# Mask-maximum rows folded through a DRAM scratch on SyncE, and three loads moved in its queue

## The chip, the cores and the metric

One core of a Trainium2 chip. The time is device microseconds of one execution of the whole kernel; lower is better. The engines are TensorE (PE), VectorE (DVE), ScalarE (ACT), GpSimd (POOL) and SyncE (SP). SP computes nothing here: it is the queue from which almost all direct transfers are issued, one after the other, each behind the semaphore waits that stand ahead of it.

## The reference

One decoder layer on 64 sequences of 128 tokens with 128 channels: self-attention (16 heads of 8 channels), cross-attention onto 77 context tokens, and a mixture of 8 experts, of which each token takes 2.

```python
x = x + _L0_attn_ref(_layernorm(x), Wq, Wk, Wv, Wff, bff)      # softmax(q k^T / sqrt(128)) v
x = x + _L0_xattn_ref(_layernorm(x), ctx, ctx, mask, ...)      # softmax(q k^T / sqrt(8)) v, masked
x = x + _L0_ffn_ref(_layernorm(x), Wp, sim_matrix, ...)        # top 2 of 8, gelu(x W1 + b1) W2 + b2
```

## The kernel before

The 64 sequences are 16 blocks (NB) of NS = 4. Every engine runs the same hand-written program `body(t, par)` for t from -3 to 17. In each t there are two phases of 19 steps (`STEPS`, the step is u):

- phase X: PE makes the self-attention scores of block t (`sc_a`, "s") beside the scores of block t+1, of which DVE takes the row maxima (`sc_m`, "m");
- phase Y: the same for cross-attention: "c" of block t-2 beside the maxima "cm" of block t-1.

All else (norms, projections, gate, the loads) is hung on single steps u of the two phases.

The scores are exact to float32 although they are made of bfloat16: q and k are split in three bfloat16 parts (`parts_q`, `parts_k`, `parts_cq`, `parts_ck`), and six products of parts stand under each other in the contraction. For that SP writes the parts to a DRAM scratch (`dump`, `stk_q` and so on) and reads them back with the heads side by side (`stack` into `qkbig`, `stack_cross` into `cbig`), six transfers per operand. The maxima too are an operand: POOL splits them in three (`shares`), PE transposes them (`maxima_T`), ACT evacuates them to `parts_m` (48 rows of 512), and `fold` moves them into three more rows under q, so that `sc_a` comes out with the maximum subtracted. `parts_m` is one buffer for "m" and "cm". In the kernel before, `fold` of "m" is six transfers on SP (L426), straight from `parts_m` to one row of `qkbig` each, behind the stacks of q and k; `fold` of "cm" is three transfers on ACT's own queue (L831), at step u = 8 of phase X (u = 6 in the last two).

The order of SP's queue in one body, before: stacks of ck and cq for block t-1 (needed at the start of phase Y), the mask mk for t, the store of x3 for t-3, dumps of q and k for t+2, of ck for t, the load of xin for t+3, the stacks of q and k for t+2 (needed at the start of the next phase X), fold of m for t+1 (needed there too), cin and xagain for t+1, dump of cq for t. In the bodies 0, 1 and 2 two stores of spare tiles (`spares`) follow.

PE waits at the start of phase X for `stacked["m"]`, `stacked["q"]` and `stacked["k"]`, at the start of phase Y for `stacked["cm"]`, `stacked["cq"]` and `stacked["ck"]`:

```python
if on_(t):
    pe.wait_ge(drained["v"].sem, drained["v"].val(t))
    pe.wait_ge(stacked["m"].sem, stacked["m"].val(t))
```

Other places that the prediction touches: `first("q")` and `evac(xnT["1"])` on ACT at u = 10 and 8 of phase X; `residual(xres, xagain, ...)` on POOL at the start of body t; `transposes("cT")` on PE at u = 9, which reads cin; `remainder` and `masks` on DVE. After the 16 blocks comes the expert part (39 tiles), which the change doesn't touch.

## Time and profile before

| | |
|---|---|
| median of 3 runs | 1137.98 us (1134.45 to 1140.97) |
| profiled execution | 1140.97 us, span 1139.2 us |
| PE busy | 81% of the span |
| DVE busy | 71% |
| ACT busy | 70% |
| POOL busy | 55% |
| granted TensorE clock | 0.94 |
| DMA | 158.82 MB, mean 139 GB/s |

The profiled execution is the slowest of the three runs, 3.0 us over the median. Busy shares are means over the attention part (to about 700 us), the two bursts and the expert part.

### The profile page before, as it was taken

Reading aid. Unit: us, or ns where it says so; the run is one execution under the profiler, and the core shown is the slowest. Engines: PE = TensorE matmul, PEld = TensorE weight load, DVE = VectorE, ACT = ScalarE, POOL = GpSimd, SP = SyncE. Lnnn points to the kernel's source line nnn. Section 1 sums busy time; section 2 is a strip of 40 time slices with the busy share of each in tenths; the row PEclk is TensorE's granted clock in tenths of the full one; section 3 lists DMA queues with packets and bytes.
Section 4 is the critical chain, followed back from the end, with each engine's and each line's share of the span. In section 5 each row is a group of like instructions: output and inputs, shape, how many; then the busy total and the mean of one; then the engine's idle time right before and its main releaser. Section 6 shows DMA issues by size and latency. Waiting matters only on the chain.

```text
span 1139.2 us, 30403 instructions
## 1 busy us (share of the span) xinstructions
PE 920.3 (81%) x11109; PEld 667.3 (59%) x11109; DVE 803.7 (71%) x2163; ACT 795.4 (70%) x1652; POOL 623.9 (55%) x823
## 2 busy tenths in 40 slices
PE   2447778888998998888998889877889999999900
PEld 1234546666666666656666656655666777787700
DVE  2743666787877877787877776474458888888816
ACT  2124547788778778777877767765778899999900
POOL 2423333466666676576576555555567556666650
PEclk9997779999999999999999989998899999999955
DMA  3245787766765766766766662661324666665329
GB/s 87 57 114 106 146 135 138 165 119 143 163 133 137 165 126 145 148 135 149 152 127 150 143 125 62 150 123 45 91 70 142 183 197 198 189 202 172 103 74 370
DMA packets 107564, 158.82 MB, mean 139 GB/s; under 512 B 16765, under 2 KB 81936, under 8 KB 102808
## 3 DMA queue, kind: packets, MB, share of 16 engines
q1 hardware_dynamic: 94536, 134.28, 51.7%
q0 software_dynamic: 9168, 17.21, 5.1%
q10 hardware_dynamic: 3712, 5.38, 1.3%
q8 instruction: 89, 1.46, 0.6%
q14 instruction: 59, 0.48, 0.2%
HBM read 103.12 MB, written 53.78 MB: 138 GB/s over the span
## 4 chain that ended last, share of the span: by engine, by line
PE 45%; DVE 18%; issue 10%; ACT 7%; POOL 7%; DMA 6%; SPq 5%; ACTq 1%; another core or an unknown queue 0%; POOLq 0%; DVEq 0%
PE pv L1627 6%; PE sc_m L1602 5%; PE wb L1585 4%; DVE negm_m L1099 4%; PE wb L1579 4%; PE wb L1574 4%; PE sc_a L1613 3%; PE pv L1856 2%; PE pv L1849 2%; PE pv L1850 2%; DVE on L1112 2%; DMA big<-y_d 2%; DVE negm_cm L1099 2%; POOL y_d L643 1%; DMA qkbig<-parts_m 1%
## 5 line engine op out<-in xcount | busy, mean ns | idle before, releaser
L857 ACT ACTIVATE probs<-sc_a 77x512 f32<-77x512 f32 (+1 forms) x512 | 301.7, 596 | 114.0 <-PE sc_a L1613 100.5
L643 POOL DMA_INDIRECT y_d<-yo,row x156 | 159.7, 1024 | 104.0 <-issue 41.2
L1099 DVE TENSOR_REDUCE negm_m<-sc_m 128x4 f32<-128x512 f32 x256 | 171.0, 683 | 57.8 <-PE sc_m L1602 52.1
L634 POOL DMA_INDIRECT xs_d<-xrow,slot_i x128 | 134.9, 1054 | 100.4 <-PE sc_a L1613 55.8
L1627 PE MATMUL pv<-probs,big 128*32 128x128 f32 x4096 | 172.0, 289 | 0.6 <-issue 0.6
L1099 DVE TENSOR_REDUCE negm_cm<-sc_m 128x4 f32<-128x308 f32 x256 | 116.5, 471 | 73.6 <-PE sc_m L1602 55.4
L1602 PE MATMUL sc_m<-qkbig 48*128 48x128 bf16 x1024 | 103.4, 234 | 51.8 <-DMA qkbig<-stk_k 17.0
L1307 DVE TENSOR_TENSOR gl<-g,gh 128x512 fp32r<-128x512 f32 x156 | 106.9, 687 | 41.3 <-ACT g L1002 24.5
L1602 PEld LDWEIGHTS sc_m<-qkbig 48*128 48x128 bf16 x1024 | 60.7, 100 | 121.0 <-issue 76.8
L1627 PEld LDWEIGHTS pv<-probs,big 128*32 128x32 f32 x4096 | 100.4, 112 | 37.8 <-issue 12.5
L1613 PE MATMUL sc_a<-qkbig 51*128 51x128 bf16 x1024 | 103.3, 229 | 8.6 <-ACT probs L857 8.5
L1613 PE MATMUL sc_a<-cbig 128*77 128x128 bf16 x1024 | 101.7, 224 | 3.9 <-issue 3.1
L1602 PE MATMUL sc_m<-cbig 125*128 125x77 bf16 x1024 | 80.1, 202 | 15.4 <-DVE negm_cm L1099 7.9
L1602 PEld LDWEIGHTS sc_m<-cbig 125*128 125x128 bf16 x1024 | 60.4, 100 | 33.2 <-DVE negm_cm L1099 18.3
L1613 PEld LDWEIGHTS sc_a<-cbig 128*77 128x77 bf16 x1024 | 70.1, 119 | 6.7 <-issue 4.2
L1856 PE MATMUL pv<-gl,vh 128*128 128x512 f32 x156 | 65.8, 422 | 4.4 <-DVE gl L1307 2.8
L1613 PEld LDWEIGHTS sc_a<-qkbig 51*128 51x128 bf16 x1024 | 60.2, 98 | 14.5 <-ACT probs L857 13.5
L1849 PE MATMUL pv<-gh,vh 128*128 128x512 f32 x156 | 63.3, 405 | 1.8 <-ACT gh L1002 1.0
L1002 ACT ACTIVATE gh<-sc_m,bias 128x512 fp32r<-128x512 f32 x78 | 54.4, 697 | 13.9 <-issue 13.5
L622 POOL TENSOR_TENSOR parts_q<-rest_q,parts_q 128x512 bf16<-128x512 f32 x16 | 20.0, 1247 | 77.7 <-ACT parts_q L839 77.7
L590 POOL TENSOR_SCALAR lnve<-lnmv 128x4 f32<-128x4 f32 x48 | 14.8, 309 | 85.1 <-DVE lnmv L1078 83.2
L1850 PE MATMUL pv<-gh,vl 128*128 128x512 f32 x156 | 61.4, 394 | 0.0
(214 smaller groups left out, 2326.2 us busy)
## 6 DMA issues: line engine op xcount, KB each, us to landing
wraw<-W_dram SPq DMA_DIRECT2D x39, 516.0 KB
xg<-xs_d SPq DMA_DIRECT2D x39, 260.0 KB
stk_q<-parts_q SPq DMA_DIRECT2D x16, 384.0 KB, 2.5
stk_k<-parts_k SPq DMA_DIRECT2D x16, 384.0 KB
qkbig<-stk_q SPq DMA_DIRECT2D x32, 192.0 KB
qkbig<-stk_k SPq DMA_DIRECT2D x32, 192.0 KB
stk_cq<-parts_cq SPq DMA_DIRECT2D x16, 384.0 KB, 2.7
cbig<-stk_cq SPq DMA_DIRECT2D x32, 192.0 KB
```

The source lines that it names most:

```text
L634: nc.gpsimd.indirect_dma_start(out=xs_d, in_=xrow[b % 2][:, c // 2, c % 2, :], in_offset=None, out_offset=bass.IndirectOffsetOnAxis(ap=slo ...
L643: nc.gpsimd.indirect_dma_start(out=y12_d, in_=yo[i % NY][:, c, :], in_offset=None, bounds_check=2 * B * S - 1, oob_is_err=False, out_offse ...
L857: nc.scalar.activation(probs[e % 4][0:rows], sc_a[e % 2][0:rows], ACT.Exp, scale=scale)\
L1002: nc.scalar.activation(part, h_banks[c], ACT.Gelu, bias=bias[i % NY][:, c:c + 1]).then_inc(g_ok.sem, 1)
L1099: nc.vector.tensor_reduce(out=negm[n][:, s, HG * g + 4 * half:HG * g + 4 * half + 4], in_=sc_m[u % 2][:, 0:4 * cols].rearrange("p (j k) -> ...
L1307: nc.vector.tensor_tensor(out=gl[c], in0=g[c], in1=hi32(gh[c]), op=ALU.subtract).then_inc(gl_ok.sem, 1)
L1602: i = nc.tensor.matmul(sc_m[u % 2][:, j * cols:(j + 1) * cols], qst[rows, slot + j, s * S:(s + 1) * S], kst[rows, slot + j, s * cols:(s + ...
L1613: i = nc.tensor.matmul(sc_a[u % 2][0:cols, j * S:(j + 1) * S], kst[rows, slot + j, s * cols:(s + 1) * cols], qst[rows, slot + j, s * S:(s ...
L1627: i = nc.tensor.matmul(pv[s // 2][VW * c:VW * (c + 1), slot * S:(slot + 1) * S], va[:, HG * s + 4 * half + c, g, :], probs[u % 4][:, c * S ...
L1849: nc.tensor.matmul(o, vh[par][:, w], gh[c], start=(c == 0), stop=False)
L1850: nc.tensor.matmul(o, vl[par][:, w], gh[c], start=False, stop=False)
L1856: nc.tensor.matmul(y_banks[par][:], vh[par][:, c * 128:(c + 1) * 128], gl[c], start=False, stop=(c == FC - 1)).then_inc(w2_done.sem, 1)
```

## The change

`fold` becomes one helper for "m" and "cm", on SP. It writes all of `parts` (48 rows) to a new DRAM scratch `mscr` in one transfer, waits until that has landed, and reads it back in two transfers of three rows. ACT's `fold` and its call go. In SP's body the loads of cin, mk and xagain for block t stand first; then the stacks of cq and ck (in this order, before it was ck and cq), then the fold of cm, then the rest as before, with the fold of m at its old place.

```diff
--- before.py
+++ after.py
@@ -128,6 +128,7 @@
         x3_v = x3_d.rearrange("(n s p) d -> n p s d", s=NS, p=S)
         stk = {"q": dram("stk_q", [3, D, T], BF16), "k": dram("stk_k", [3, D, T], BF16),
                "cq": dram("stk_cq", [3, D, T], BF16), "ck": dram("stk_ck", [3, D, TC], BF16)}
+        mscr = {"m": dram("mscr", [3, H, T], BF16), "cm": dram("cmscr", [3, H, T], BF16)}
         xs_d = dram("xs_d", [SLOTS, DW])
 
 
@@ -273,8 +274,9 @@
         part3 = {n: sem(f"{n}_part3") for n in part1}
         split = {n: sem(f"{n}_split", 4) for n in ("m", "cm")}
         dumped = {n: sem(f"{n}_dumped", 16) for n in ("q", "k", "cq", "ck")}
+        dumped["m"], dumped["cm"] = sem("m_dumped", 16), sem("cm_dumped", 16)
         stacked = {n: sem(f"{n}_stacked", 16 * c) for n, c in
-                   {"q": NG * len(RUNS), "k": NG * len(RUNS), "cq": NG * len(RUNS), "ck": NG * len(RUNS), "m": NG * 3, "cm": 3}.items()}
+                   {"q": NG * len(RUNS), "k": NG * len(RUNS), "cq": NG * len(RUNS), "ck": NG * len(RUNS), "m": NG, "cm": NG}.items()}
         max_f = {n: sem(f"{n}_sc_filled", UNITS) for n in ("m", "cm")}
         max_ok = {n: sem(f"{n}_max_ok", UNITS) for n in ("m", "cm")}
         st_f = {n: sem(f"st_{n}_filled", UNITS) for n in ("s", "c")}
@@ -423,22 +425,30 @@
                         for g in range(NG):
                             sp.dma_start(dst[row:row + DH * left, g * HG:(g + 1) * HG, :], view[g]).then_inc(stacked[n].sem, 16)
 
-                def fold(b, dst):
-
-                    sp.wait_ge(drained["m"].sem, drained["m"].val(b))
+                def fold(n, b, dst):
+
+                    sp.wait_ge(drained[n].sem, drained[n].val(b))
+                    sp.dma_start(mscr[n].rearrange("c h t -> (c h) t"), parts[n][:]).then_inc(dumped[n].sem, 16)
+                    sp.wait_ge(dumped[n].sem, dumped[n].val(b))
+                    view = mscr[n].rearrange("c (g j) t -> g c j t", g=NG)
                     for g in range(NG):
-                        for c in range(3):
-                            row, head = GP * g + KS + c, H * c + HG * g
-                            sp.dma_start(dst[row:row + 1, :, :], parts["m"][head:head + HG, :]).then_inc(stacked["m"].sem, 16)
+                        to = dst[GP * g + KS:GP * g + KM - GP, :, :] if n == "m" else dst[CS:CR, g * HG:(g + 1) * HG, :]
+                        sp.dma_start(to, view[g]).then_inc(stacked[n].sem, 16)
 
                 def body(t, par):
+                    if on_(t):
+                        wait_block(sp, filled["cT"], t - 1)
+                        sp.dma_start(cin[:], ctx_v[t]).then_inc(c_in.sem, 16)
+                        wait_block(sp, mb_ok, t - 1)
+                        sp.dma_start(mk[:], mask_v[t]).then_inc(mk_in.sem, 16)
+                        wait_block(sp, xres_ok, t - 1)
+                        sp.dma_start(xagain[:], x_v[t]).then_inc(xa_in.sem, 16)
                     if on_(t - 1):
-                        for n, dst in (("ck", cks), ("cq", cqs)):
+                        for n, dst in (("cq", cqs), ("ck", cks)):
                             wait_block(sp, st_f["c"], t - 3)
                             stack_cross(n, t - 1, dst[1 - par])
-                    if on_(t):
-                        wait_block(sp, mb_ok, t - 1)
-                        sp.dma_start(mk[:], mask_v[t]).then_inc(mk_in.sem, 16)
+                    if on_(t - 2):
+                        fold("cm", t - 2, cqs[par])
                     if on_(t - 3):
                         sp.wait_ge(drained["y_c"].sem, drained["y_c"].val(t - 3))
                         sp.dma_start(x3_v[t - 3], x3[:]).then_inc(x3_st.sem, 16)
@@ -458,11 +468,7 @@
                             wait_block(sp, st_f["s"], t)
                             stack(n, t + 2, dst[par])
                     if on_(t + 1):
-                        fold(t + 1, qs[1 - par])
-                        wait_block(sp, filled["cT"], t)
-                        sp.dma_start(cin[:], ctx_v[t + 1]).then_inc(c_in.sem, 16)
-                        wait_block(sp, xres_ok, t)
-                        sp.dma_start(xagain[:], x_v[t + 1]).then_inc(xa_in.sem, 16)
+                        fold("m", t + 1, qs[1 - par])
                     if t == NB - 1:
                         load(0)
                         load(1)
@@ -828,12 +834,6 @@
                         i = nc.scalar.activation(p[:, place[n][0], :], src, ACT.Identity, bias=bias[:, 0:1])
                     i.then_inc(part1[n].sem, 1)
 
-                def fold(b, dst):
-
-                    act.wait_ge(drained["cm"].sem, drained["cm"].val(b))
-                    for c in range(3):
-                        act.dma_start(dst[CS + c:CS + c + 1, :, :], parts["cm"][H * c:H * (c + 1), :]).then_inc(stacked["cm"].sem, 16)
-
                 def second(n, b):
                     act.wait_ge(drained[n].sem, drained[n].val(b))
                     nc.scalar.activation(parts[n][:, 1, :], rest[n][:], ACT.Copy).then_inc(part2[n].sem, 1)
@@ -883,8 +883,6 @@
                                                  ACT.Copy).then_inc(drained["cv"].sem, 1)
                         if u == 7 and t < NB and on_(t - 2):
                             evac(parts["cm"][:], "cm", t - 2, 0, rows=3 * H)
-                        if u == (8 if t < NB else 6) and on_(t - 2):
-                            fold(t - 2, cqs[par])
                         if u == 8 and on_(t + 2):
                             evac(xnT["1"][:], "x1T", t + 2, 0)
                         if u == 9 and on_(t):
```

## Rows read from the trace of the kernel before

**Rows 1.** The page, part 1: busy time, share of the span, instructions.
```profile
PE 920.3 (81%) x11109; PEld 667.3 (59%) x11109; DVE 803.7 (71%) x2163; ACT 795.4 (70%) x1652; POOL 623.9 (55%) x823
```

**Rows 2.** Windows, a phase X and a Y: length, PE, PEld, DVE, ACT, POOL, clock, DMA.
```profile
536.55:557.38 20.83, 18.63 (x303) 11.95 (x303) 18.54 (x37) 16.20 (x33) 13.90 (x20) 1.00 0.64 135
557.38:577.82 20.44, 19.10 (x314) 15.14 (x315) 14.31 (x62) 16.59 (x43) 12.74 (x22) 1.00 0.76 161
```

**Rows 3.** Timeline of SP's queue over one block (start, length, line, transfer).
```profile
519.13 2.30 SPq L411 DMA_DIRECT2D qkbig<-stk_q  x6
521.52 2.19 SPq L411 DMA_DIRECT2D qkbig<-stk_k  x6
524.40 4.02 SPq L432 DMA_DIRECT2D qkbig<-parts_m  x6
538.61 0.38 SPq L392 DMA_DIRECT2D stk_cq<-parts_cq  x1
539.09 2.41 SPq L424 DMA_DIRECT2D cbig<-stk_ck  x6
541.60 2.55 SPq L424 DMA_DIRECT2D cbig<-stk_cq  x6
```

**Rows 4.** Timeline of PE: the first scores of phases X, one of Y.
```profile
76.95 0.62 PE L1602 MATMUL sc_m<-qkbig 48*128 48x128 bf16 x8 [10.34 <-DMA qkbig<-parts_m]
117.60 0.62 PE L1602 MATMUL sc_m<-qkbig 48*128 48x128 bf16 x8 [4.16 <-DMA qkbig<-parts_m]
156.43 0.62 PE L1602 MATMUL sc_m<-qkbig 48*128 48x128 bf16 x8 [2.71 <-issue]
178.81 0.30 PE L1602 MATMUL sc_m<-cbig 125*128 125x77 bf16 x4 [1.37 <-DMA cbig<-parts_m]
450.47 0.39 PE L1602 MATMUL sc_m<-qkbig 48*128 48x128 bf16 x4
536.55 0.38 PE L1602 MATMUL sc_m<-qkbig 48*128 48x128 bf16 x4 [1.02 <-issue]
```

**Rows 5.** Windows of 2 us around the drain of the DMA queue, same columns.
```profile
534.00:536.00 2.00, 1.53 (x18) 0.50 (x18) 0.86 (x7) 1.06 (x3) 1.92 (x2) 1.00 0.71 122
536.00:538.00 2.00, 1.45 (x18) 1.10 (x19) 1.68 (x4) 1.01 (x3) 1.49 (x2) 1.00 0.19 59
540.00:542.00 2.00, 2.00 (x34) 1.53 (x34) 2.00 (x4) 1.81 (x5) 2.00 (x3) 1.00 1.03 282
552.00:554.00 2.00, 2.00 (x31) 0.94 (x33) 2.00 (x5) 2.00 (x5) 1.02 (x2) 1.00 0.63 169
554.00:556.00 2.00, 1.59 (x40) 1.02 (x40) 2.00 (x2) 2.00 (x5) 1.84 (x2) 1.00 0.07 20
```

**Rows 6.** DMA issues: count, KB each, median us from issue to landing.
```profile
stk_q<-parts_q SPq DMA_DIRECT2D x16, 384.0 KB, 2.5
xagain<-x_dram SPq DMA_DIRECT2D x16, 256.0 KB
cin<-ctx_dram SPq DMA_DIRECT2D x16, 154.0 KB
mk<-mask_dram SPq DMA_DIRECT2D x16, 154.0 KB
```

**Rows 7.** Timeline of ACT and DVE behind ACT's three issues, steps 8 to 10.
```profile
546.62 1.79 ACTq L835 DMA_DIRECT2D cbig<-parts_m  x3
548.74 0.60 ACT L819 ACTIVATE xnT<-wb 128x512 f32<-128x512 f32 x1 [1.67 <-issue]
550.94 0.69 DVE L1099 TENSOR_REDUCE negm_m<-sc_m 128x4 f32<-128x512 f32 x1 [0.77 <-PE sc_m L1602]
461.26 2.85 ACTq L835 DMA_DIRECT2D cbig<-parts_m  x3
```

**Rows 8.** Timeline of POOL and PE: who reads the moved loads.
```profile
539.80 1.27 POOL L617 TENSOR_TENSOR xres<-xagain,bff_b 128x512 f32<-128x512 f32 x1
547.63 0.48 PE L1574 MATMUL wb<-ident,cin 77*128 77x77 f32 x4
```

## The prediction

> **What bounds the kernel now.** I read the page first: over the whole span PE is the busiest engine at 81%, DVE and ACT have some 70% [rows 1]. No engine is full, so the next view is the windows over one block, that is one phase X and one phase Y [rows 2]. A block takes 41.3 us there. In X, PE is busy for 18.6 and DVE for 18.5 of 20.8 us; in Y, PE for 19.1 of 20.4. The DMA engines are busy 64% and 76%. So two things run neck and neck: the engines' work, and a chain of transfers. The timeline of SP's queue shows that chain [rows 3]: behind the end of phase X the stacks of q and k are issued from 519.13 to 523.71, then the fold of m from 524.40 to 528.42. PE starts the next phase X at 536.55, after 1.02 us of idling which the trace puts on no engine [rows 4], and the DMA share falls from 0.71 to 0.19 at just that time [rows 5]. The start of phase X is thus released when SP's queue has drained, and the last thing in it that PE waits for is the fold of m. The first two starts name it outright: 10.34 and 4.16 us for qkbig<-parts_m [rows 4]. Of the 15 phases X that need a fold of m, eight begin with PE idle, from 0.06 us up; the others, like that at 450.47, do not wait, and there the engines end last. The start of phase Y hangs in the same way on the fold of cm and the cross stacks; only at 178.81 does PE wait for it, 1.37 us. In the later blocks the queue has drained by 554 to 556 and phase Y starts at 557.38 [rows 2, 5].
>
> **The fold of m.** Removed: six small transfers straight behind the stacks, issued in 4.02 us [rows 3], all of it while the queue was still full. Added: one dump to DRAM behind the same stacks, SP's wait for it, and two transfers that can be issued only then. The dump can't land before the stacks ahead of it have drained, so the second hop is bare: two issues at 2.30/6 = 0.38 us each [rows 3], and 2.5 us from an issue to its landing, as the nearest transfer between SBUF and DRAM that finds the queue nearly empty [rows 6]. That is 0.38 + 2.5 = 2.9 us. Against it stands that one small transfer and not six trails the stacks. No row prices that: nothing at least, and at most the last window of high share, 2.0 us [rows 5]. I take 1.1 us, the middle. So the release of phase X comes 1.8 us later, with bounds of 0.9 and 2.9.
>
> The Trainium skill ("DMA: Bandwidth & Descriptors", Anatomy of one DMA) gives about 2.0 us as the fixed cost of one DMA, most of it the receipt of the write; the trace's 2.5 us is the same thing with 384 KB of data in it [rows 6]. By that figure the bounce would cost some 0.5 us less in each of 15 blocks, an estimate of 7 us less in all.
>
> **The fold of cm.** Removed from ACT: three issues, 1.79 us, once 2.85 [rows 7]. Behind them ACT's evacuation of xnT stood 1.67 us late, from which the projection of q follows, and DVE then idled 0.77 us for PE. DVE is the engine with least room in phase X (2.3 us of 20.8), so I take 0.6 us as what a phase X gets shorter, with bounds of 0 and 1.5. Added: the same bounce as above, 1.8 us, at the end of the cross stacks. While SP waits for the dump, the store of x3 and the dump of q are queued behind it; the stacks of q wait for the dump of k too, which POOL makes ready only 1.3 us after phase X has ended, so that wait is hidden by POOL's work unless the dump lands after the phase's end.
>
> **The three loads ahead.** They are 154 + 154 + 256 = 564 KB [rows 6]. Before, cin and xagain came behind the fold of m and mk behind the cross stacks, so they delayed nothing. Now they stand ahead of the cross stacks. At the best rate shown, 282 GB/s [rows 5], they hold the queue for 2.0 us, at 141 GB/s for 4.0. They are read in pieces of 512 bytes, so I take 3.5. Their issues cost nothing: SP used to issue the stacks of ck in the time in which the dump of cq lands, and issues the loads there now. POOL read xagain at 539.80 and PE cin at 547.63 [rows 8]; issued at about 539.5, xagain lands some 4 us later. POOL's residual then waits so long, behind it the copies and scatters of the expert rows, but nobody needs those before the norm of x3 in phase Y. cin has 8 us. The new order of cq and ck alone costs nothing: PE waits for both.
>
> **The start of phase Y, later blocks.** The queue drains 3.5 + 1.8 = 5.3 us later. It had 3.4 us to spare (554 against 557.38), so 1.9 us are uncovered. But the cross stacks count from the dump of cq, which follows the end of phase Y and not the start of X; as X starts later by its own wait, and is 0.6 shorter, some 1 us of it is covered. What is left, under 1 us, does not lengthen the block: the next release, the fold of m, counts from the end of phase X and is now later than the engines' end of phase Y by more than that.
>
> **The sum.** Later blocks, 11 of them: 1.8 for the bounce, less 0.6 of slack on average at the start of X (eight of 15 starts have none, the rest some 1.2, my guess within 0 and 2), less 0.6 for ACT: 0.6 each, 6 us. The first two starts of X wait already, have no fold of cm: 1.8 each, 3.6 us. In bodies 1 to 3 the stores of spare tiles fill the queue too, and phase Y starts when it has drained (178.81 [rows 4]): there the 5.3 us stand bare, less 1.8 by which X starts later anyhow, so 3.5 us, of which I take 3.2 for the shorter phase X; 9.6 us. The expert part gains and loses nothing. In all 6 + 3.6 + 9.6 = 19 us. Against the profiled execution, 1140.97 us (span 1139.2, 1.8 around it), that makes 1160; that execution is 3.0 above the median, so against the median I predict 1157 us. With all bounds low (bounce 0.9, loads 2.0) it is 1.8 + 6 + 0 = 8, so 1146; with all high (bounce 2.9, loads 4.0, ACT gives nothing) 5.8 + 3 x 4.0 + 11 x 2.3 = 43, so 1181. That is the forecast's own range.
>
> **Rivals.**
> - *Faster: ACT's issues decide.* If phase X shortens by the full 0.77 us that DVE idled, and the bounce costs no more than the slack that it meets (bounce 0.9 or less, slack over 1), the 14 phases with a fold give 14 x 0.8 = 11 us: 1127 us. For it: PE, DVE and ACT all show idling behind the three issues [rows 7]. Against it: eight of 15 starts of X have no slack at all. It decides where the bounce is under 0.8 us.
> - *No change.* Bounce 1.2 and ACT's gain 0.8 cancel, and the cross stacks keep their cover also in the first bodies: 1138 us, within 5. For it: seven starts of X are bound by the engines.
> - *SP as the bound.* SP's wait for the dump of cm ends after phase X in every block, so the dumps and stacks of q and k, hence the next release, slip by the uncovered 1.9 us as well. Then each of the 11 later blocks costs 0.6 + 1.9 = 2.5, 28 us instead of 6: 1179 us. For it: 5.3 us against 3.4 of room. Against it: POOL is late too.
> - *The change of loads is hidden everywhere* (the first bodies cost 1.8 and no more): 1138 + 6 + 9 = 1153, inside the forecast.
>
> **How the numbers follow.** The forecast has 0.54, SP as the bound 0.14, no change 0.17, faster 0.15. A measurement tells 0.5% (5.7 us) from no change. Slower by more than that: 0.54 + 0.14, with 0.02 taken off for the forecast's low edge, and as much added to no change: 0.66, 0.19, 0.15. The range for 8 in 10 goes from 1130 (part of the faster case) to 1180.
>
> **What the profile after would show.** Right: no issue of ACT's in phase X and no idling ahead of xnT; two transfers of mscr to qkbig some 0.1 us after the dump's landing; PE idle ahead of most phases X by 1 to 2 us; PE idle ahead of phase Y for 3 to 5 us in bodies 1 to 3, and little later; POOL waiting for xagain. Wrong: starts of X without idling (the bounce is hidden), phases X shorter by over 0.8 us, phases Y that wait in every block (SP as the bound), or a changed expert part.

## The result, and the profile after

The changed kernel takes 1190.13 us (median of 4 runs, 1180.97 to 1193.39), the kernel before 1139.47 us on the same chip (4 runs, 1134.45 to 1143.74): 1.0433 times as long, with a 95% interval of 1.0358 to 1.0509. That is 51 us. The forecast was 1157 us, 19 more than before: right in the direction, out of its range (1130 to 1180) in the time. The profiled execution took 1183.4 us, 42.4 more than that of before.

The page, part 1 (after [rows 1]) and the first line of part 4, the chain that ended last:

```profile
PE 925.3 (78%) x11109; PEld 683.2 (58%) x11109; DVE 797.5 (67%) x2163; ACT 795.6 (67%) x1652; POOL 619.4 (52%) x823
PE 45%; DMA 13%; DVE 12%; issue 11%; POOL 7%; ACT 6%; SPq 5%; POOLq 0%; DVEq 0%; ACTq 0%; another core or an unknown queue 0%
```

No engine has more work by over 1%. The time is waiting, and phases that take longer at a lower clock. Both show in the second view, windows over one phase X, one phase Y, and the first 3.6 us of that Y and its rest (columns as in [rows 2]):

```profile
529.49:552.45 22.96, 18.61 (x306) 11.98 (x303) 19.48 (x37) 17.62 (x36) 10.71 (x16) 1.00 0.59 121
552.45:577.00 24.55, 20.61 (x315) 16.64 (x316) 15.14 (x63) 17.36 (x44) 18.05 (x26) 0.93 0.60 139
552.45:556.00 3.55, 3.55 (x33) 3.43 (x34) 2.38 (x7) 1.25 (x4) 3.39 (x4) 0.52 0.13 42
556.00:577.00 21.00, 17.07 (x286) 13.21 (x284) 12.77 (x58) 16.11 (x41) 14.66 (x23) 1.00 0.68 155
```

Phase X was 20.83 and phase Y 20.44 us long there [rows 2]. The third row shows that Y begins at a granted clock of 0.52, the lower of TensorE's two levels. The timeline of PE, the first scores of phases X (qkbig) and Y (cbig), beside [rows 4]:

```profile
116.06 0.62 PE L1600 MATMUL sc_m<-qkbig 48*128 48x128 bf16 x8 [5.38 <-DMA qkbig<-mscr]
155.66 0.62 PE L1600 MATMUL sc_m<-qkbig 48*128 48x128 bf16 x8 [4.27 <-issue]
179.72 0.42 PE L1600 MATMUL sc_m<-cbig 125*128 125x77 bf16 x4 [3.69 <-DMA cbig<-cmscr]
227.95 0.30 PE L1600 MATMUL sc_m<-cbig 125*128 125x77 bf16 x4 [3.95 <-DMA cbig<-cmscr]
507.96 0.30 PE L1600 MATMUL sc_m<-cbig 125*128 125x77 bf16 x4 [2.79 <-DMA cbig<-cmscr]
552.45 0.30 PE L1600 MATMUL sc_m<-cbig 125*128 125x77 bf16 x4 [2.26 <-DMA cbig<-cmscr]
577.00 0.38 PE L1600 MATMUL sc_m<-qkbig 48*128 48x128 bf16 x4 [2.33 <-issue]
```

PE now waits ahead of phase Y in nearly every block, and where the trace names the wait it is the second hop of the fold of cm. Of before, one start of Y alone waited more than 0.4 us [rows 4]; the others do not wait, or look like this one, in which DVE ends the wait and no transfer:

```profile
557.38 0.32 PE L1602 MATMUL sc_m<-cbig 125*128 125x77 bf16 x4 [0.27 <-DVE negm_m L1099]
```

The landings say it more plainly. In the changed kernel 10 of the eleven later phases Y start within 0.25 us of the landing of the fold of cm, in the kernel before none does. SP's queue over the block of the windows, beside [rows 3]:

```profile
532.49 0.39 SPq L394 DMA_DIRECT2D stk_cq<-parts_cq  x1
532.92 0.43 SPq L441 DMA_DIRECT2D cin<-ctx_dram  x1
533.39 0.56 SPq L443 DMA_DIRECT2D mk<-mask_dram  x1
534.00 0.55 SPq L445 DMA_DIRECT2D xagain<-x_dram  x1
535.28 2.63 SPq L426 DMA_DIRECT2D cbig<-stk_cq  x6
538.00 3.06 SPq L426 DMA_DIRECT2D cbig<-stk_ck  x6
541.11 0.31 SPq L431 DMA_DIRECT2D cmscr<-parts_m  x1
549.17 0.55 SPq L436 DMA_DIRECT2D cbig<-cmscr  x2
549.76 0.38 SPq L454 DMA_DIRECT2D x_d<-x  x1
554.90 0.38 SPq L394 DMA_DIRECT2D stk_q<-parts_q  x1
```

The dump of cm, issued at 541.11, lands behind the stacks at 548.94; SP issues the second hop 0.23 us later, it lands at 552.26, and phase Y starts at 552.45. From the dump of cq to the start of Y one transfer leads to the next, 20 us in all.

Where the 42 us of the profiled execution lie: the phase X that begins at 156.43 before begins 0.8 us earlier after, the next (198.0) 2.2 us later, that at 663.88 is 44.6 later, that at 706.7 47.5 later, and the expert part gives some 5 us back. So the start costs 2 us and each of the eleven blocks between some 3.85.

The table has means over the eleven later blocks of each profiled execution, in us (the first of them is the first phase X that starts after 190 us; "landing" and "room" take every phase X that starts between 190 and 680 us, which are eleven or twelve). "Landing" is the time from the issue of the dump of cq to the landing of the last piece of the fold of cm, "room" what is left from there to the start of Y (0.2 us where the landing itself releases Y), "half clock" the time at a granted clock under 0.9 per block. All kernels are explained in the next section.

| kernel | ratio to before (95%) | block | PE idle ahead of Y | ahead of X | landing | room | half clock |
|---|---|---|---|---|---|---|---|
| before | | 42.4 | 0.25 | 0.22 | 16.7 | 2.06 | 0.9 |
| after | 1.043 (1.036 to 1.051) | 46.2 | 2.14 | 0.45 | 21.0 | 0.38 | 5.3 |
| a1, fold of m bounced | 1.013 (1.005 to 1.021) | 43.2 | 0.22 | 0.68 | 17.0 | 2.40 | 2.2 |
| a2, fold of cm bounced | 1.015 (1.006 to 1.025) | 44.0 | 1.04 | 0.16 | 18.9 | 0.53 | 3.1 |
| a3, loads ahead | 1.014 (1.006 to 1.022) | 43.3 | 0.34 | 0.48 | 17.5 | 2.02 | 1.9 |
| a4, cm on SP, direct | 1.001 (0.998 to 1.005) | 42.3 | 0.33 | 0.00 | 16.2 | 2.28 | 1.2 |
| b1, loads back | 1.035 (1.026 to 1.043) | 45.6 | 2.52 | 0.00 | 20.5 | 0.22 | 4.7 |
| b2, both folds direct | 1.015 (1.009 to 1.022) | 43.6 | 0.47 | 0.30 | 18.4 | 1.25 | 2.8 |
| b3, PE kept busy | 1.047 (1.038 to 1.057) | 45.8 | 0.46 | 0.62 | 20.4 | 1.11 | 2.5 |
| c1, xagain alone ahead | 1.004 (1.001 to 1.008) | 42.6 | 0.26 | 0.07 | 17.5 | 1.54 | 1.2 |
| c2, cin and mk ahead | 1.002 (0.998 to 1.006) | 42.6 | 0.34 | 0.02 | 17.1 | 1.54 | 1.2 |
| c3, a3 with POOL later | 1.011 (1.007 to 1.014) | 42.3 | 0.35 | 0.15 | 17.7 | 1.06 | 0.9 |
| c4, after with POOL later | 1.043 (1.036 to 1.049) | 45.8 | 2.54 | 0.02 | 20.6 | 0.38 | 4.7 |
| c5, fold of m earlier | 0.996 (0.993 to 0.999) | 41.9 | 0.15 | 0.16 | 17.0 | 1.56 | 0.3 |
| d1, cm direct | 1.032 (1.026 to 1.038) | 44.6 | 0.43 | 1.66 | 18.3 | 2.64 | 4.3 |
| d2, m direct | 1.042 (1.037 to 1.048) | 46.7 | 2.94 | 0.00 | 21.0 | 0.23 | 5.9 |
| d3, b1 in the old order | 1.016 (1.009 to 1.023) | 43.5 | 1.07 | 0.38 | 18.9 | 0.47 | 1.6 |
| d4, c5 with xin earlier | 1.002 (0.999 to 1.006) | 42.4 | 0.24 | 0.03 | 17.2 | 1.34 | 1.2 |
| e1, after in the old order | 1.043 (1.035 to 1.052) | 44.7 | 1.64 | 0.51 | 20.0 | 0.41 | 4.3 |
| e2, new order alone | 1.006 (1.003 to 1.009) | 43.3 | 0.25 | 0.37 | 18.3 | 1.14 | 2.5 |

The ratio is the measure; the other columns come from one execution each and say where the time lies. They can be off by more than some tenths: e1 has the ratio of the changed kernel and a block that is 1.5 us shorter. Read the column "landing" against "PE idle ahead of Y": up to 18.4 us PE hardly waits (0.5 at most), at 18.9 for 1.0, at 20 for 1.6, from 20.4 on for 2.1 to 2.9 (b3 fills its wait with work). The second table counts, of eleven starts each, those that come within 0.25 us of the landing that they need: for Y that of the fold of cm, for X that of the last piece of m or k. The last column is the mean time from that last landing to the start of X.

| kernel | starts of Y at the landing | starts of X at the landing | room ahead of X |
|---|---|---|---|
| before | 0 | 4 | 0.87 |
| a1, m bounced | 0 | 9 | 0.24 |
| a2, cm bounced | 8 | 1 | 2.24 |
| a3, loads ahead | 2 | 4 | 1.12 |
| d3, both bounced | 10 | 6 | 1.03 |
| d1, after with cm direct | 2 | 8 | 0.37 |
| d2, after with m direct | 9 | 0 | 3.28 |
| b1, after with loads back | 10 | 0 | 2.55 |
| after | 10 | 3 | 1.64 |

### The profile page after: what moved, and what is told of

Same layout as the page of the kernel before. It is cut to its first block, busy times and chain, and to the rows that moved or that the text cites. A ratio compares the mean times of both kernels' runs of the same rounds, so it can differ in the third digit from the quotient of the medians.

```text
span 1181.6 us, 30355 instructions
## 1 busy us (share of the span) xinstructions
PE 925.3 (78%) x11109; PEld 683.2 (58%) x11109; DVE 797.5 (67%) x2163; ACT 795.6 (67%) x1652; POOL 619.4 (52%) x823
## 3 DMA queue, kind: packets, MB, share of 16 engines
q8 instruction: 89, 1.46, 0.6%
## 4 chain that ended last, share of the span: by engine, by line
PE 45%; DMA 13%; DVE 12%; issue 11%; POOL 7%; ACT 6%; SPq 5%; POOLq 0%; DVEq 0%; ACTq 0%; another core or an unknown queue 0%
PE pv L1625 6%; PE sc_m L1600 6%; DMA cmscr<-parts_m 6%; PE wb L1583 4%; PE sc_a L1611 4%; PE wb L1577 4%; PE wb L1572 3%; PE pv L1847 2%; PE pv L1854 2%; PE pv L1848 2%; DMA cbig<-cmscr 2%; PE wb L1660 2%; DMA big<-y_d 2%; DVE negm_m L1097 2%; DMA mscr<-parts_m 2%
## 5 line engine op out<-in xcount | busy, mean ns | idle before, releaser
L649 POOL DMA_INDIRECT y_d<-yo,row x156 | 161.7, 1037 | 95.5 <-issue 42.3
L640 POOL DMA_INDIRECT xs_d<-xrow,slot_i x128 | 139.5, 1090 | 116.0 <-PE sc_a L1611 75.0
L1600 PE MATMUL sc_m<-qkbig 48*128 48x128 bf16 x1024 | 102.6, 233 | 60.3 <-DMA qkbig<-mscr 17.7
L1600 PE MATMUL sc_m<-cbig 125*128 125x77 bf16 x1024 | 85.7, 211 | 49.6 <-DMA cbig<-cmscr 27.9
L1611 PE MATMUL sc_a<-cbig 128*77 128x128 bf16 x1024 | 106.4, 231 | 2.8 <-ACT probs L857 2.0
L1600 PEld LDWEIGHTS sc_m<-cbig 125*128 125x128 bf16 x1024 | 66.9, 106 | 66.7 <-issue 46.5
L623 POOL TENSOR_TENSOR xres<-xagain,bff_b 128x512 f32<-128x512 f32 x16 | 20.5, 1283 | 117.9 <-DMA xagain<-x_dram 117.9
L1611 PEld LDWEIGHTS sc_a<-cbig 128*77 128x77 bf16 x1024 | 74.1, 125 | 5.6 <-ACT probs L857 4.3
```

What stands on the lines that cost most here:

```text
L640: nc.gpsimd.indirect_dma_start(out=xs_d, in_=xrow[b % 2][:, c // 2, c % 2, :], in_offset=None, out_offset=bass.IndirectOffsetOnAxis(ap=slo ...
L649: nc.gpsimd.indirect_dma_start(out=y12_d, in_=yo[i % NY][:, c, :], in_offset=None, bounds_check=2 * B * S - 1, oob_is_err=False, out_offse ...
L1600: i = nc.tensor.matmul(sc_m[u % 2][:, j * cols:(j + 1) * cols], qst[rows, slot + j, s * S:(s + 1) * S], kst[rows, slot + j, s * cols:(s + ...
L1611: i = nc.tensor.matmul(sc_a[u % 2][0:cols, j * S:(j + 1) * S], kst[rows, slot + j, s * cols:(s + 1) * cols], qst[rows, slot + j, s * S:(s ...
```

## The experiments

The kernels a1 to a4, c1 to c3, c5, d4 and e2 are made from the kernel before, the others (b1 to b3, c4, d1 to d3 and e1) from the one after. Each diff is cut to its core; the functions that it calls are those of the kernel before or of the change.

### One part alone

**a1, the fold of m through DRAM.**

```diff
-                        fold(t + 1, qs[1 - par])
+                        fold("m", t + 1, qs[1 - par])
```

> The kernel before with the fold of m alone through the DRAM scratch (on SP, at its old place); the fold of cm stays on ACT's queue, the loads stay where they were. Theory A (the loss sits at the start of phase Y, where PE waits for the fold of cm, and in the clock that follows the idling): phases X start some 1 to 2 us later where they waited before, the whole is 0.5 to 1.5% slower, 1145 to 1157 us, a small part of the 51 us. Rival B (the bounce of m is the loss): 1170 us or more. By the prediction's price, 1.8 us for each of 15 starts less slack: 1157 us.

The landing of m trails that of the stack of k by 3.06 us (mean) in place of 1.38: the bounce costs 1.7 us in the chain, the forecast's 1.8. In time it costs 1.3%, 15 us. PE's idling ahead of X grows by 0.46 us only, but nine of eleven phases X now start 0.2 us behind the landing of m, before four [second table]. Such a start:

```profile
453.83 0.55 SPq L436 DMA_DIRECT2D qkbig<-mscr  x2
456.61 0.38 PE L1606 MATMUL sc_m<-qkbig 48*128 48x128 bf16 x4 [1.03 <-issue]
```

The last piece lands at 456.41. A landing 1.7 us later that takes 0.6 us of room with it (0.24 for 0.87) leaves 1.1 us, and the block is 0.9 us longer.

**a2, the fold of cm on SP through DRAM.**

```diff
+                    if on_(t - 2):
+                        fold_cm("cm", t - 2, cqs[par])
...
-                        if u == (8 if t < NB else 6) and on_(t - 2):
-                            fold(t - 2, cqs[par])
```

> The kernel before with the fold of cm alone on SP through the scratch, behind the cross stacks and the mask; m is folded directly, the loads of cin and xagain stay behind it. Theory A: the dump of cm lands at the end of the cross stacks, 14.5 us after the dump of cq is issued, its return 3 us later, 17.5 us; phase Y starts 18 to 19.6 us after it, so it is only just covered: within 1% of before, and ACT's 1.8 us of issues are gone, 1130 to 1150 us. Rival C (SP standing in its wait delays the dumps and stacks of q and k): 1160 us or more.

The landing is 2.2 us later, as much as the room of 2.06, and PE begins to wait ahead of Y for 1.04 us on average: eight of eleven phases Y start at the landing. It costs 1.5%, 1158 us, more than the expectation's 1150 and just short of the 1160 of its rival. That rival, SP as the bound, is told apart by the queue: SP's wait for the dump should hold back what is queued behind it. The dump of k follows the end of phase X by 1.62 us on average, in the kernel before by 1.51. It is not held back. SP's queue in one block:

```profile
559.84 0.31 SPq L439 DMA_DIRECT2D cmscr<-parts_m  x1
566.36 0.56 SPq L444 DMA_DIRECT2D cbig<-cmscr  x2
566.97 0.38 SPq L458 DMA_DIRECT2D x_d<-x  x1
568.14 0.38 SPq L394 DMA_DIRECT2D stk_q<-parts_q  x1
```

The queue is free again 0.8 us before it has the dump of q to issue.

**a3, the three loads ahead.**

```diff
                 def body(t, par):
+                    if on_(t):
...
+                        sp.dma_start(cin[:], ctx_v[t]).then_inc(c_in.sem, 16)
...
+                        sp.dma_start(mk[:], mask_v[t]).then_inc(mk_in.sem, 16)
...
+                        sp.dma_start(xagain[:], x_v[t]).then_inc(xa_in.sem, 16)
```

> The kernel before with only cin, mk and xagain loaded at the head of SP's body. Both folds stay direct, the order of ck and cq too. Theory A: the cross stacks drain 3 to 4 us later, 17.5 to 18 us after the dump of cq, and phase Y starts up to 1 us late in the later blocks, more in bodies 1 to 3: 1140 to 1155 us. Rival D (POOL's wait for xagain delays what hangs on POOL): 1165 us or more, with phases X longer inside, not at their ends.

The last cross stack lands 2.35 us later after the dump of cq (16.81 for 14.46), but the direct fold of cm lands 1.56 sooner behind it, so the landing of cm moves by 0.8 only. It costs 1.4%. The dump of k now follows phase X by 2.77 us, before by 1.51: POOL is late.

**a4, the fold of cm on SP, direct.**

```diff
+                        sp.dma_start(dst[CS + c:CS + c + 1, :, :], parts["cm"][H * c:H * (c + 1), :]).then_inc(stacked["cm"].sem, 16)
...
-                        act.dma_start(dst[CS + c:CS + c + 1, :, :], parts["cm"][H * c:H * (c + 1), :]).then_inc(stacked["cm"].sem, 16)
```

> The kernel before with ACT's three issues of the fold of cm made by SP instead, behind the cross stacks and the mask, still straight from SBUF to SBUF. It prices what ACT gets back. If ACT's issues held phase X up by 0.6 us a block: 1130 us (0.7% faster); by nothing: 1138 us. If the three rows, now at the tail of SP's own ring, come later than on ACT's: up to 1145 us.

ACT has lost its three issues and nothing comes of it, 1.0011 (0.9975 to 1.0047). PE and ACT in one block, beside [rows 7]:

```profile
463.34 0.63 PE L1574 MATMUL wb<-ident,xn 128*128 128x128 f32 x4 [0.48 <-ACT parts_m L827]
464.00 0.60 ACT L827 ACTIVATE xnT<-wb 128x512 f32<-128x512 f32 x1 [0.33 <-PE wb L1574]
```

The evacuation of xnT comes 0.33 us after ACT is free, in place of 1.67, and it is PE now that it waited for. The own time of phase X is 21.43 us, before 21.41: ACT's 1.79 us of issues were covered.

### The change less one part

**b1, the loads back in their old places.**

```diff
-                        sp.dma_start(cin[:], ctx_v[t]).then_inc(c_in.sem, 16)
...
+                        sp.dma_start(cin[:], ctx_v[t + 1]).then_inc(c_in.sem, 16)
```

> The changed kernel with cin, mk and xagain loaded where the kernel before loads them (mk behind the cross stacks, cin and xagain behind the fold of m). The folds go through the scratch, ck and cq in the new order. Theory A (the start of phase Y, later by loads plus bounce): the queue ahead of the fold of cm is 3 to 4 us shorter, phase Y waits seldom, PE's clock stays up: two thirds or more of the 51 us come back, 1145 to 1158 us. If the bounces are the loss: 1170 us or more.

3.5%: four fifths of the loss are still there, with PE waiting for 2.5 us ahead of Y. The expectation was that two thirds would come back. So the loads aren't the loss. What is left are the two bounces, 1.3 and 1.5%, and the new order of cq and ck, which is measured last (e2).

```profile
449.62 0.42 PE L1600 MATMUL sc_m<-cbig 125*128 125x77 bf16 x4 [2.38 <-issue]
471.68 0.39 PE L1600 MATMUL sc_m<-qkbig 48*128 48x128 bf16 x4
```

**b2, both folds direct on SP, the rest as changed.**

```diff
-                        fold("cm", t - 2, cqs[par])
+                        fold_cm(t - 2, cqs[par])
...
-                        fold("m", t + 1, qs[1 - par])
+                        fold(t + 1, qs[1 - par])
```

> The changed kernel with both folds straight from SBUF to SBUF on SP (six and three transfers), the loads and the order of cq and ck as in the change. Theory A: the return trip of 3 us goes from the end of the cross stacks, phase Y waits some 0 to 1 us: most of the loss comes back, 1140 to 1155 us. If the loads ahead are the loss by themselves (cross stacks late, or POOL late): 1165 us or more.

Loads and order alone: 1.5%. The two bounces on top of them cost 2.8% more, the larger part of the loss.

**b3, PE kept busy over the wait for cm.** It adds 40 matmuls whose result the next scores overwrite.

```diff
                         pe.wait_ge(drained["cv"].sem, drained["cv"].val(t - 2))
+                        for k in range(FILL):
+                            nc.tensor.matmul(sc_m[0][:, 128 * (k % 4):128 * (k % 4 + 1)], ones[:], identb[:], start=True, stop=True)
                         pe.wait_ge(stacked["cm"].sem, stacked["cm"].val(t - 2))
```

> The changed kernel with 40 matmuls of 128 columns on constants ahead of PE's wait for the fold of cm at the start of every phase Y; their result is overwritten by the scores that follow. They take some 2.2 us, as long as the wait that PE now idles in. Theory A with the clock as its second half: no idling of PE over 2 us is left at the start of Y, the granted clock stays at 1.00 in phase Y where it is now 0.87 to 0.93, and a phase Y is 1 to 1.5 us shorter: 1172 to 1182 us. If the clock falls for another reason: 1190 us or more, with the same stretches of half clock.

The window over a phase Y, columns as in [rows 2], shows the full clock back:

```profile
553.20:574.40 21.20, 19.10 (x318) 15.13 (x316) 14.56 (x63) 16.43 (x42) 14.60 (x23) 1.00 0.66 158
```

The half clock in Y falls from 3.2 to 0.8 us, Y's own time (from its first score to PE's last work in it) from 21.81 to 21.27 us, and the time of the kernel doesn't, against the expectation: 1.047 (1.038 to 1.057) for 1.043 (1.036 to 1.051) of after. So most of the half clock in Y follows from the wait. But the run does not show that the clock costs nothing. The 40 matmuls take 2.41 us in every block, whether the wait is that long or not, and in eight of the eleven blocks they still ran when the fold of cm had landed: from the landing to the start of Y there are 1.11 us, in the changed kernel 0.38. What Y gained behind its start, the filler took ahead of it. A gain of up to some 0.8% lies inside the intervals besides.

### POOL, and an earlier fold

**c1, xagain alone ahead, and c2, cin and mk alone ahead.** Both are a3 with one part of its diff.

> The kernel before with only the load of xagain moved to the head of SP's body; cin and mk stay. The loads together cost 1.4%. Theory D (POOL stands still until xagain has landed, then has all its work of phase X before it, and makes the last parts of q and k late): nearly all of it comes from xagain, 1.0 to 1.5% slower, and POOL idles some 4 to 6 us ahead of xres. Rival E (564 KB more ahead of the cross stacks): xagain is 256 of the 564 KB, 0.6%.

> The kernel before with only cin and mk at the head of SP's body, xagain at its old place. Theory D: no engine waits for these two early in phase X, within 0.5% of before. Rival E (bytes ahead of the cross stacks, 308 of 564 KB): 0.8% slower.

0.4% and 0.2%, of which only the first can be told from nothing, and hardly. Together they cost 1.4%. The landing of cm doesn't tell why: it is at 17.5 us in a3 as in c1. What differs is the dump of k, which follows phase X by 1.34 and 1.31 us in c1 and c2 and by 2.77 in a3.

**c3 and c4, POOL's residual moved behind the shares of m**, in a3 and in the changed kernel. In the changed kernel POOL stands still for xagain, for 4.0 to 10.7 us in the later blocks; one line of its timeline, of a long one:

```profile
543.49 1.26 POOL L623 TENSOR_TENSOR xres<-xagain,bff_b 128x512 f32<-128x512 f32 x1 [9.77 <-DMA xagain<-x_dram]
```

```diff
-                    if on_(t):
-                        wait_block(pool, drained["y_s"], t - 1)
-                        pool.wait_ge(xa_in.sem, xa_in.val(t))
-                        residual(xres, xagain, bff_b, xres_ok)
...
                         shares("m", t + 1)
+                    if on_(t):
...
+                        residual(xres, xagain, bff_b, xres_ok)
```

> The kernel with the three loads at the head (a3_loads_first), and in POOL's order the residual that reads xagain moved from the start of the body to behind the last parts of k and the split of the maxima. The transfers are the same, only POOL no longer waits early. Theory D: the 1.4% go, within 0.4% of before. Rival E: 1.4% stay.

> The changed kernel with POOL's residual that reads xagain moved behind the last parts of k and the split of the maxima. If POOL's standstill adds to the two bounces as the single runs suggest (1.3, 1.5 and 1.4% against 4.3% together): 1.2 to 1.6% come back, 2.8 to 3.1% slower than before. If the queue's length is what the loads cost: 4.3% stay.

In both, POOL is no longer late: the dump of k follows phase X by 1.27 and 1.46 us. In a3's place it may give a little (1.011 for 1.014, the intervals overlap), in the changed kernel none that could be told (1.043 for 1.043). POOL's standstill isn't the loss.

**c5, the fold of m between the halves of the stack of k**, in the kernel before.

```diff
-                        for n, dst in (("q", qs), ("k", ks)):
-                            wait_block(sp, st_f["s"], t)
-                            stack(n, t + 2, dst[par])
+                        wait_block(sp, st_f["s"], t)
+                        stack("q", t + 2, qs[par])
+                        stack("k", t + 2, ks[par], (0,))
                     if on_(t + 1):
                         fold(t + 1, qs[1 - par])
+                    if on_(t + 2):
+                        stack("k", t + 2, ks[par], (1,))
```

> The kernel before with the fold of m issued between the two halves of the stack of k instead of behind them. The trace of before has m landing 1.4 us after k, and PE waiting for it at half of the starts of phase X. If the last landing sets the start: the mean wait shrinks by up to 1 us a block, 0.3 to 1% faster, 1128 to 1136 us. If the drain of the ring sets it whatever stands last: within 0.3%.

0.9957 (0.9928 to 0.9987): the only kernel that beats the one before, by 5 us. What PE waits for at the start of X is issued three transfers sooner, and it lands 2.3 us ahead of the stack of k in place of 1.4 us behind it. SP's queue:

```profile
516.94 1.04 SPq L411 DMA_DIRECT2D qkbig<-stk_k  x3
520.01 4.01 SPq L432 DMA_DIRECT2D qkbig<-parts_m  x6
524.06 1.21 SPq L411 DMA_DIRECT2D qkbig<-stk_k  x3
```

### Taking the changed kernel apart by pairs

**d1, cm direct on SP, m bounced, loads and order as changed.** Its edit is the first half of b2's.

> The changed kernel with only the fold of cm taken back to direct transfers (on SP); m still goes through the scratch, the loads and the order of cq and ck are the change's. If the start of phase Y is where the change's loss is paid, the 2.3 us of waiting there go: 2.5 to 3% slower than before instead of 4.3%. If m's bounce and POOL carry it: 4% stay.

3.2% (1.026 to 1.038): 1.2% given back, less than the 1.3 to 1.8% expected. The wait ahead of Y is gone, and the wait ahead of X, which had been small in the changed kernel, is there in its place (1.66 us for 0.45, and eight of eleven phases X start at the landing for three):

```profile
508.11 0.58 PE L1606 MATMUL sc_m<-qkbig 48*128 48x128 bf16 x4 [3.00 <-issue]
531.71 0.31 PE L1606 MATMUL sc_m<-cbig 125*128 125x77 bf16 x4 [0.28 <-DVE negm_m L1103]
```

**d2, m direct, cm bounced.** The second half of b2's edit.

> The changed kernel with only the fold of m taken back to direct transfers; cm still goes through the scratch. In the trace after, PE waits at the start of phase X in 3 of 11 later blocks only, so if one wait has taken the other's place the bounce of m is now nearly free and little comes back: 3.7 to 4.3% slower than before. If the parts just add: 3.0%.

Nothing that could be told is given back, 1.042 (1.037 to 1.048) for 1.043 (1.036 to 1.051): the bounce of m, 1.3% alone, is nearly free in the changed kernel. Phase X does not begin with a wait once phase Y has begun late, since the chain of m counts from the end of the phase X before that Y: the room ahead of X is 3.28 us here, and 2.55 in b1, where m is bounced.

```profile
600.73 0.44 PE L1608 MATMUL sc_m<-cbig 125*128 125x77 bf16 x4 [3.44 <-issue]
622.07 0.39 PE L1608 MATMUL sc_m<-qkbig 48*128 48x128 bf16 x4
```

**d3, b1 in the old order of ck and cq.**

```diff
-                        for n, dst in (("cq", cqs), ("ck", cks)):
+                        for n, dst in (("ck", cks), ("cq", cqs)):
```

> Both folds through the scratch, the loads at their old places, and the order ck, cq of before; against b1_loads_back only the order differs. If the order matters where nothing stands ahead of the stacks (cq must wait for its dump to land, 2.7 us, in which ck could have moved): phase Y starts 1 to 2 us earlier, 2.3 to 2.9% slower than before instead of 3.4%. If it is nothing, as predicted: 3.4%.

Both bounces, with order and loads of old, cost 1.6% (1.009 to 1.023), no more than one of them alone. Against b1 (1.026 to 1.043) this one line is worth 1.8%.

**d4, c5 with the load of xin earlier**, behind the store of x3.

```diff
+                    if on_(t + 3):
+                        wait_block(sp, ln_ok["1"], t + 2)
+                        sp.dma_start(xin[:], x_v[t + 3]).then_inc(x_in.sem, 16)
                     if on_(t + 2):
```

> The kernel with the fold of m between the halves of the stack of k (c5_fold_mid), and the load of xin (256 KB) moved from ahead of the stacks of q and k to behind the store of x3 in phase X, where the queue has room. The stacks can start 1 to 1.4 us earlier: if the landing of k and m is what bounds the later blocks, 0.5 to 1% faster than before; if c5_fold_mid already reached the engines' pace, 0.4% as there; if the longer queue in phase X delays the fold of cm, 0%.

No gain; c5's is lost (1.002, 0.999 to 1.006).

### The order

**e1, the changed kernel with d3's line, and e2, the kernel before with the line reversed.**

> The changed kernel with the stacks of ck ahead of those of cq, as before the change; everything else is the change. With the loads at their old places this order was worth 1.8% (3.4 against 1.6%). If the loads now fill the time in which cq's dump lands, the order is worth little here: 3.8 to 4.3% slower than before. If it is worth the same: 2.5%.

> The kernel before with only the order of the stacks of ck and cq swapped to cq, ck. The ring then stands idle while cq's dump lands, so the cross stacks drain some 2 us later, about the 2.06 us that the fold of cm has to spare in the trace of before. If that cover holds: 0 to 0.6% slower; if the order costs by itself what it costs beside the bounces: 1.8%.

In the changed kernel no worth of the order can be told (1.043, 1.035 to 1.052, for 1.043, 1.036 to 1.051), alone it costs 0.6%. SP's queue in e2 shows why, beside [rows 3]:

```profile
540.18 0.38 SPq L392 DMA_DIRECT2D stk_cq<-parts_cq  x1
542.71 2.78 SPq L424 DMA_DIRECT2D cbig<-stk_cq  x6
545.58 2.25 SPq L424 DMA_DIRECT2D cbig<-stk_ck  x6
```

The stack of cq can't be issued before its dump has landed. With ck first, SP issued its stack 0.10 us behind the dump [rows 3]; with cq first it stands for 2.15 us, and the last cross stack lands 2.2 us later. In the changed kernel the three loads are issued in just that gap. In e1's profiled execution the landing of cm is still 1.0 us earlier than in the changed kernel's, so it is the ratio alone that says so.

## Why the prediction was wrong

**The step that failed** is the last of "The start of phase Y, later blocks": that what is uncovered there "does not lengthen the block". The sizes ahead of it held fairly well. The forecast had the queue 5.3 us later against 3.4 us of room, 1.9 uncovered; measured, the landing of cm is 4.2 us later (21.0 for 16.7) against a room of 2.06, and PE idles 1.9 us more ahead of Y. The room had been read from the drain of the DMA share [rows 5], which isn't the landing; that the two errors cancel was luck. Then it took off 1 us for a later start of X, and dropped the rest because the release of X "is now later". It is the other way round. The chain of m starts at the end of phase X and has all of phase Y to run: the later that Y starts, the later it ends, and the more room that chain has. So the wait ahead of X stays small (0.45 us for 0.22, where 1.2 more was forecast; 0.00 in b1 and 0.02 in c4, which bounce m too), its room is 1.64 us for 0.87, and the wait ahead of Y stays whole, since the chain of cm counts from the end of Y, through the dump of cq, to the next start of Y. The phase X is now as long as that chain: 2.6 us from the start of X to the dump, 21.0 to the landing, 0.4 to the start, together the 23.9 us that phase X takes from its start to that of Y (21.7 before). d1 and d2 show the two waits trading places.

**What a block lost**, 3.85 us for the forecast's 0.6: 1.9 of PE's wait ahead of Y, 0.2 ahead of X, 1.3 in the own time of Y and 0.4 in that of X. The own time, 1.7 in all, goes with the half clock. The three later phases Y of the changed kernel that have no half clock take 20.5 us, as those of before do; the eight that have it, 4.4 us each on average, take 22.3. In the kernel before, eight phases X without it take 21.0 us and three with 3.4 us of it 22.5. The two go together in nearly every kernel here, but cause and effect are not separated by it: a phase can be long and low in clock because its engines wait.

**The bounce, +1.8 us at the start of X**: right in size (1.7), the second hop of 2.9 too (3.1 from 549.17 to 552.26). Its place in the sum was wrong: alone it makes a block 0.9 us longer (a1), in the changed kernel nothing that can be told (d2). The Trainium skill ("DMA: Bandwidth & Descriptors", Anatomy of one DMA) gives some 2.0 us as the fixed cost of a DMA, fitted on transfers that GpSimd issues. SP issues the hop here; from its second issue, at some 549.45, to the landing it took 2.8 us, and the rows' 2.5 was nearer.

**ACT's relief, 0.6 us**: nothing (a4). The idling of 1.67 us was seen rightly, but xnT was not what phase X waited for.

**The loads, 3.5 us**: 2.4 us in a3, at the stacks; 0.8 at the fold. With the order, in b2, 1.6. Their price in time was 1.4% alone, 0.9% on top of b1 (where the intervals overlap).

**"The new order of cq and ck alone costs nothing"**: 0.6% alone (e2), 1.8% beside the bounces (d3 to b1), nothing that can be told beside the loads (e1). The argument, that PE waits for both, looked at who reads and not at when SP can issue. That it held in the changed kernel was luck: the loads fill the gap there.

**xagain lands some 4 us after its issue**: 6.1 on average in the later blocks, 3.6 to 9.4 (534.00 to 543.36 in the block shown). The dump of cq and the other loads are in flight with it. That nobody needs POOL's work was nearly right: 0 to 0.4%.

**The first bodies, 13 us**: 2 us at 198 us. The waits are there: 1.2 and 1.6 us more ahead of the two first phases X (5.38 and 4.27 for 4.16 and 2.71 [rows 4]), 3.69, 3.95 and 3.6 us ahead of the first phases Y, as forecast. But these starts themselves lie 1.5 and 0.8 us earlier than before, since what stands ahead of them ran that much shorter in this execution, and of the waits ahead of Y only the first lies ahead of 198 us; those of the next two are part of the loss per block.

**The rivals.** *SP as the bound* named a time (1179) nearer to the result than the forecast's, and a sign that came true, phases Y that wait in every block. Its mechanism fell: in a2 the dump of k is not held back, and where it is late (2.93 us in the changed kernel, 1.51 before) POOL is the reason, which c4 takes away without gain. *Faster* fell with a4. *No change* fell with the result, and its price for the bounce with a1: 1.3% from the bounce of m alone.

**The sum** has two small slips: eleven times 0.6 is 6.6 and not 6, and the middle of 0 and 2.0 is 1.0 and not 1.1. Together they are under 2 us.

**Do the parts add?** By the times alone nearly, and that is no proof of either view, since such a sum is uncertain by a point or more. The parts alone cost 1.3 (m), 1.5 (cm), 1.4 (loads) and 0.6% (order). Their sums against what was measured: the changed kernel 4.8 for 4.3, b1 3.4 for 3.5, d1 3.3 for 3.2, e1 4.2 for 4.3, b2 2.0 for 1.5, d2 3.5 for 4.2, d3 2.8 for 1.6. Only d3 is clearly less than its sum. What plain addition doesn't give is where the time lies: m alone is paid at the starts of X (a1), and in b1 and the changed kernel, with cm bounced as well, mostly at those of Y (in d3 at both) [second table]. The landing of cm orders most kernels: up to 18.4 us they cost 1.5% or less, at 18.9 some 1.5 to 1.6%, from 20 on 3.5 to 4.7%. The exception is d1, 18.3 us and 3.2%, which pays at X.

**What stays open.** Whether the half clock lengthens the phases or only goes with what does; a filler that stops when the transfer lands was not tried. And a3, which costs 1.4% though the landing of cm stays in its room on average (in two of eleven blocks it is used up) and PE waits only some tenths more; POOL's lateness is at most a part of it (c3).

## What to carry to other kernels

Before a step is priced, write down for every wait from which event its chain counts and which chains run while it waits: a wait that delays the start from which another chain has its room hides that other one, and a wait whose chain counts from the end of the very stage that it delays is paid in every block. Read the room of a transfer from its landing to the instruction that needs it, not from the drain of the queues, block by block, and spend it once over all parts of a change. It was 2.06 us ahead of Y here and 0.87 ahead of X, where 3.4 and 0.6 had been taken. That four parts of a change sum to about its loss doesn't show that they are paid where they were paid alone: count the starts that come right behind a landing. And when the order of issues is changed, look at which transfer can be issued at once and which has to wait for its own dump.

## What the runs showed of the hardware

- A wait of PE for 2.26 us ahead of Y is followed by 3.55 us at a granted clock of 0.52 (552.45 to 556.00), one for 3.95 us by 3.60 us at 0.55 (228.00 to 231.60). A wait is not always followed so: behind the 2.33 us ahead of the phase X at 577.00 it stays at 1.00 (577.00 to 598.00). With the wait filled with matmuls it stays at 1.00 in nine of eleven phases Y, and the kernel is not faster (b3). The Trainium skill ("TensorE: Matmul & The Clock Gate", HAM oscillation) counts the time at half rate, halved, as what the throttle costs; by that rule the 4.3 us more of half clock per block would be an estimated 2.2 us of the 3.85. The traces are a little below it: the phases' own time grew by 1.7 us, and a phase Y with 4.4 us of half clock is 1.9 us longer than one without. b3 takes away 2.8 us of half clock and its blocks are 0.4 us shorter, with the filler's own delay in them.
- A bounce through DRAM behind a full queue costs little more than one direct fold of six pieces: m lands 3.06 us behind the stacks in place of 1.38. The first hop of cm itself takes 7.8 us in the block shown (541.11 to 548.94; 5.4 to 12.5 in the later blocks), behind the cross stacks in the queue.
- Small transfers issued among large ones of the same queue delay them little: in c5 the six pieces of m cost the stack of k 1.4 us (16.75 for 15.31 us from the first issue of the stack of q to the landing of that of k), and land 2.3 us ahead of it.
